# Operands of VectorE moved to PSUM in the edge stages of a graph network

**Profiler page.** How to read it: one execution, slowest core, us unless ns; L and a number is a source line. 1 busy time by engine, 2 the same in 40 slices (tenths; PEclk the granted TensorE clock), 3 DMA queues, 4 the chain that set the end, 5 groups by cost and what they waited for, 6 DMA issues and landing times. The chain is left out here.

```text
span 3542.4 us, 82319 instructions
## 1 busy us (share of the span) xinstructions
PE 3015.2 (85%) x22671; PEld 2267.9 (64%) x22671; DVE 2544.1 (72%) x8331; ACT 2297.3 (65%) x8890; POOL 2128.5 (60%) x2224
## 2 busy tenths in 40 slices
PE   7399999999999874999966499999898989864998
PEld 5266666666666553899954266666666666534998
DVE  6288787888787775344455488888888888784777
ACT  3277676777676632444423389989898888863665
POOL 3577777777777256566631677777777777262000
PEclk9599998999899855999988699999999999956999
DMA  7655555555555266322258555555555555242222
GB/s 182 135 142 136 133 142 135 135 143 134 136 141 129 57 210 177 103 78 78 78 164 230 134 145 144 148 139 141 141 146 140 139 140 139 66 156 79 68 68 66
DMA packets 534216, 460.40 MB, mean 130 GB/s; under 512 B 315117, under 2 KB 457059, under 8 KB 533790
## 3 DMA queue, kind: packets, MB, share of 16 engines
q0 software_dynamic: 90400, 250.88, 25.6%
q1 hardware_dynamic: 442429, 204.60, 23.1%
q10 hardware_dynamic: 960, 0.01, 0.0%
HBM read 378.47 MB, written 76.70 MB: 128 GB/s over the span
## 5 line engine op out<-in xcount | busy, mean ns | idle before, releaser
L902 POOL DMA_INDIRECT e1g<-rows,srcE x832 | 832.3, 1000 | 264.8 <-issue 251.6
L1169 DVE TENSOR_TENSOR acc<-acc,ps 128x384 f32 x1664 | 902.4, 542 | 117.1 <-PE ps L1194 78.5
L902 POOL DMA_INDIRECT e0g<-rows,srcE x832 | 810.2, 974 | 260.8 <-issue 249.9
L1181 ACT ACTIVATE e1msg<-e1g,e1wt 128x32 f32<-128x32 f32 x4160 | 904.0, 306 | 48.4 <-PE ps L1194 43.9
L1181 ACT ACTIVATE e0msg<-e0g,e0wd 128x64 f32<-128x64 f32 x2704 | 688.6, 334 | 79.4 <-PE ps L1194 64.5
L1193 PE MATMUL ps<-e1onehot,e1msg 128*128 128x128 f32 x3328 | 591.8, 302 | 70.9 <-DVE e1msg L1143 35.5
L1193 PE MATMUL ps<-e0onehot,e0msg 128*128 128x128 f32 x3328 | 632.0, 316 | 7.8 <-issue 2.1
L1193 PEld LDWEIGHTS ps<-e1onehot,e1msg 128*128 128x128 f32 x3328 | 452.0, 197 | 177.8 <-DVE acc L1169 102.6
L1193 PEld LDWEIGHTS ps<-e0onehot,e0msg 128*128 128x128 f32 x3328 | 470.9, 205 | 120.0 <-issue 67.2
L1194 PE MATMUL ps<-e0onehot,e0wt 128*4 128x128 f32 x1664 | 337.0, 286 | 0.0
L1194 PE MATMUL ps<-e1onehot,e1wt 128*8 128x128 f32 x1664 | 333.3, 283 | 0.0
(11 more groups left out here) (346 smaller groups left out, 4756.9 us busy)
## 6 DMA issues: line engine op xcount, KB each, us to landing
e0relrow<-rel_rows SPq DMA_DIRECT2D x52, 512.0 KB
e1relrow<-rel_rows SPq DMA_DIRECT2D x52, 512.0 KB
ex_xs<-xs SPq DMA_DIRECT2D x56, 257.0 KB, 2.8
e0g<-rows,srcE POOLq DMA_INDIRECT x832
e0edw<-edst SPq DMA_DIRECT2D x832, 3.0 KB
e1g<-rows,srcE POOLq DMA_INDIRECT x832
e1edw<-edst SPq DMA_DIRECT2D x832, 6.0 KB
t_ya<-yab SPq DMA_DIRECT2D x24, 512.0 KB, 6.9
```

The lines of the kernel that those rows point to most:

```text
L902: nc.gpsimd.indirect_dma_start(g[:, u, j, :], None, k.rows, bass.IndirectOffsetOnAxis(ap=row, axis=0),).then_inc(S(f"gathered{u}"), 16)
L1169: nc.vector.tensor_tensor(window, window, aggr[j % NSLOT], ALU.add).then_inc(S("added"), 1)
L1181: last = nc.scalar.activation(msg[:, j % NSLOT, h * DH:(h + 1) * DH], g[:, u, j, h * DH:(h + 1) * DH], ACT.Copy, scale=weight(u, j)[:, h, :])
```

**Starting point.**

| | us |
|---|---|
| median of three runs | 3535.67 |
| the profiled execution, its own time | 3544.5 |
| span of its profile | 3542.4 |
| busy: TensorE / VectorE / ScalarE / GpSimd | 3015.2 / 2544.1 / 2297.3 / 2128.5 |
| gathers of edge stage 0: first and last start | 113.9 to 1176.5 |
| gathers of edge stage 1: first and last start | 1958.3 to 3043.0 |

**Task.**

```python
e = e_src[src] + e_dst[dst]
e = jnp.where(e >= 0, e, NEG_SLOPE * e)
emax = jax.ops.segment_max(e, dst, num_segments=n)
ex = jnp.exp(e - emax[dst])
denom = jax.ops.segment_sum(ex, dst, num_segments=n)
a = ex / denom[dst] * dist          # second layer: no dist
m = ft[src] * a
out = jax.ops.segment_sum(m, dst, num_segments=n)
```

**Modification.** The iota row that the one-hot comparison reads is copied into bank 7 of PSUM at the start of a stage (as float32; before it was a bfloat16 row in SBUF). The softmax weights of each chunk are copied by VectorE into bank 7, two buffers in turn, and VectorE's own messages read them there; ScalarE and TensorE read the weights in SBUF as before. In stage 0 VectorE waits for its own product ahead of the copy. The rescaling factor moves from bank 7 to bank 5.

```diff
-        psX, psR, psA, psF = ps[0:R, 4, 0:P], ps[:, 5, 0:R], ps[:, 6, 0:R], ps[:, 7, 0:3]
+        psX, psR, psA, psF = ps[0:R, 4, 0:P], ps[:, 5, 0:R], ps[:, 6, 0:R], ps[:, 5, 480:483]
+        psI = ps[:, 7, 2 * P:3 * P]
+        psW = [ps[:, 7, q * P:q * P + R] for q in range(2)]
...
                         nc.vector.tensor_tensor(hj(wd[:, u, :]), hj(wt[:, u, :]), dist, ALU.mult).then_inc(S("weights"), 1)
+                        dve.wait_ge(S("weights"), n)
                     else:
                         dve.sem_inc(S("weights"), 1)
+                    nc.vector.tensor_copy(psW[c % 2], (wd if layer == 0 else wt)[:, u, :]).then_inc(S("weights_ps"), 1)
...
-                nc.vector.tensor_scalar(onehot[:, j % NSLOT, :], k.iota_b[:, :], relc[:, u, j:j + 1], None, ALU.is_equal).then_inc(S("onehot"), 1)
+                nc.vector.tensor_scalar(onehot[:, j % NSLOT, :], psI, relc[:, u, j:j + 1], None, ALU.is_equal).then_inc(S("onehot"), 1)
...
-                                        weight(u, j).to_broadcast([P, H, DH]), ALU.mult).then_inc(S("msg_dve"), 1)
+                                        hj(psW[c % 2])[:, :, j:j + 1].to_broadcast([P, H, DH]), ALU.mult).then_inc(S("msg_dve"), 1)
...
-                        dve.wait_ge(S("weights"), c + 1)
+                        dve.wait_ge(S("weights_ps"), c + 1)
...
+                nc.vector.tensor_copy(psI, k.iota[:, :]).then_inc(S("carry_init"), 1)
```

More of the change, by code:

```diff
@@ L1231, in _ @@
                 nc.vector.memset(frow[:, :], 1.0).then_inc(S("carry_init"), 1)
-                dve.wait_ge(S("carry_init"), 4)
+                dve.wait_ge(S("carry_init"), 5)
                 for name in ("diff", "zz0", "carried", "ce"):
@@ L1257, in _ @@
                 pe.sem_inc(S("expanded"), 4)
-                pe.wait_ge(S("carry_init"), 4)
+                pe.wait_ge(S("carry_init"), 5)
                 scores_before("pe", lambda *x: pe_scores(pe, *x))
@@ L1271, in _ @@
                 act.sem_inc(S("frow"), 1)
-                act.wait_ge(S("carry_init"), 4)
+                act.wait_ge(S("carry_init"), 5)
                 scores_before("act", lambda *x: act_scores(act, *x))
```

**Outcome.** Faster: a run takes 0.52% less time than it did.

The change takes 3534.58 us down to 3519.07 us (medians of five runs each); the ratio is 0.9948, 95% interval 0.9936 to 0.9961. In a second comparison it took 3515.82 us against 3536.74 us, ratio 0.9939 (0.9921 to 0.9958). So it is 15 to 21 us faster; the forecast was 3509 us.

What follows compares the result with a forecast made beforehand. GpSimd's gathers were taken to bound both edge stages; about 25 us off stage 1 and 5 off stage 0, less about 3 us for copies and a wait, gave 3509 us, with 3488 to 3531 eight times in ten.

Steps and rivals of the forecast that it cites:

- The main cause: Edge stages: collisions with VectorE on a shared path into SBUF stretch gathers, 22 us in stage 0, 44 us in stage 1.
- The pace: Both edge stages: 832 gathers of 0.947 us plus 0.30 us between them make a floor of 1038 us per stage.
- Which operation: VectorE's one-hots and messages both stop holding gathers; together about 25 us off stage 1 and 5 off stage 0.
- What stays: Big comparisons, scans and small copies keep stretching gathers: two fifths of stage 1's 44 us, most of stage 0's 22 us.
- The price: VectorE's 104 weight copies and stage 0's wait fall into consumers' 200 us of waiting, costing about 3 us of gain.
- The way to slower: VectorE: slower one-hots 67 us, copies with waits 45 us, nearly all outlasting slack, near 3560 us; chance of slower 0.09.
- The factor's bank: Moving the rescaling factor to another PSUM bank alters no work.

Runs made afterwards that it cites:

- e1g: Not a run: the buffer that GpSimd's indirect gather writes in the timeline row of stage 1, in the kernel before; that gather took 0.96 us.

**Why the prediction came out near, and where it was off.**

**The main cause, shown.** In stage 1 GpSimd's gathers set the pace, and VectorE's messages, which read two operands from SBUF, held up the gathers that began beside them. With the weights copied to PSUM but the messages reading SBUF, stage 1's gathers summed to 831.3 us and the kernel took 3534.7 us; with the messages reading the copies, 810.5 us and 3513.0 us. One operand makes that difference, at the same copies and waits, and the kernel before took 3533 to 3537 us beside them.

The Trainium skill (SBUF — State Buffer, Who interferes with whom) says that a VectorE instruction with two inputs in SBUF contends with a GpSimd instruction that reads SBUF. The traces agree: 54 gathers that began while such a message ran lost 9.5 us in the kernel before, and 72 that began beside a message with one operand in PSUM lost nothing.

**The pace.** The forecast said that gathers, at least 0.946 us each and some 0.30 us apart, set the length of both edge stages. In the main that held: 26 us off the gathers (21 in stage 1, 5 in stage 0) became 15 to 21 us off the kernel, and the gains of the six kernels tried afterwards follow what came off their gathers to within some 6 us, and don't follow the granted clock (0.894 in the kernel of 3513.0 us and in that of 3534.7). It doesn't hold for a stage's end, where the consumers of the last rows set the pace; see the price below.

**Which operation.** The forecast had both changed operations, one-hot and message, stop holding the gathers, and put one sum on both. This step missed: the one-hot's move is not needed. With the weights alone in PSUM the kernel took 3513.0 us, and with the full change 3515.8 us beside it, which the intervals don't tell apart. The one-hot alone in PSUM gave 3521.6 us, since much of the loss came from a one-hot that stopped a gather with a message next in line (12.5 us of stage 1), and either move ends that. For the one-hot this rests on such counts: from PSUM it also runs slower, and no kernel moved its row at an unchanged pace. With both of its inputs in SBUF and the messages reading PSUM, stage 1's gathers rose from 811.5 to 817.6 us and the kernel from 3515.8 to 3520.1.

**What stays.** I estimated that two fifths of stage 1's 44 us of stretching would stay, 18 us; 23 us stayed (811.3 - 788). Gathers met the big comparison of 2048 elements more often than before: by the VectorE instruction running 60 to 170 ns behind a gather's start, 17 stretched gathers with 7.5 us before, 36 with 16.7 us after. Why they did was not tested. Stage 0, with fewer messages on VectorE, gave the 5 us forecast in its gathers, but lost it again at its end in the profiled execution, as shown below.

**The price.** The forecast put 3 us of cost on the copies of the weights and their waits and nothing on the slower one-hot, as if the consumers' waiting for gathers, 200 us, would take up all the rest. The copies and waits by themselves cost nothing that shows: with them made and the messages still reading SBUF the kernel took 3534.7 us against 3533.0, ratio 1.0006 (0.9993 to 1.002). The term that failed is the nothing for the one-hot. Read from PSUM, it holds VectorE's next instruction off for 262 ns from its start, not 196 (medians over the stage), and stage 1 used up its slack: ScalarE's waiting for gathers fell from 115.0 us in 44 waits to 49.1 us in 6, while TensorE's waiting for VectorE's messages rose from 35.5 to 52.6 us. Behind the last gather's start the last accumulation began 46.8 us later before (3089.8 - 3043.0) and 51.8 us later after (3067.4 - 3015.6); with the weights alone in PSUM 47.1 us (3058.6 - 3011.5). So some 5 us are given back at the end of stage 1. These rows are of the accumulation's line (starts, first to last), before, after and with the weights alone:

```profile
L1169 DVE TENSOR_TENSOR acc<-acc,ps x1664: 515/547/603, 160.3 to 3089.8; 128x384 f32 x185
```

```profile
L1173 DVE TENSOR_TENSOR acc<-acc,ps x1664: 515/536/558, 155.3 to 3067.4; 128x384 f32 x185
```

```profile
L1173 DVE TENSOR_TENSOR acc<-acc,ps x1664: 515/546/603, 156.5 to 3058.6; 128x384 f32 x185
```

Stage 0 gave back as much in that execution: its last accumulation began 41.2 us behind its last gather's start before (1217.7 - 1176.5) and 46.5 us after (1212.9 - 1166.4). The same rows for stage 0 alone, before and after:

```profile
L1169 DVE TENSOR_TENSOR acc<-acc,ps x832: 515/554/603, 160.3 to 1217.7; 128x384 f32 x167
```

```profile
L1173 DVE TENSOR_TENSOR acc<-acc,ps x832: 515/535/558, 155.3 to 1212.9; 128x384 f32 x167
```

**The sum.** Measured from the start of a stage's first gather to that of its last accumulation, in one trace of each kernel (us; the measured gain is against the kernel before beside it):

| kernel | stage 0 | stage 1 | off both stages | measured gain |
|---|---|---|---|---|
| before | 1103.8 | 1131.5 | | |
| the change, first comparison | 1104.2 | 1115.4 | 15.7 | 15.5 |
| the change, second comparison | 1101.2 | 1115.3 | 18.8 | 20.9 |
| weights alone in PSUM | 1099.5 | 1109.8 | 26.0 | 23.7 |
| one-hot's row alone in PSUM | 1104.9 | 1116.5 | 13.9 | 15.2 |
| the change, one-hot with two inputs in SBUF | 1107.4 | 1118.2 | 9.7 | 16.6 |
| copies made, messages reading SBUF | 1101.7 | 1132.8 | 0.8 | -1.7 |
| factor's bank alone | 1104.9 | 1130.2 | 0.2 | 1.2 |

So in the traces of the first comparison the 26 us of gathers came to 16 us in the edge stages: 16 in stage 1 and nothing in stage 0. (The two spans, 3542.4 and 3517.9 us, differ by more, as the execution profiled before was 9 us slower than its median; 5.2 us of it lie ahead of the first gather.) The sum fits within 4 us in each row but one: it leaves 7 us of the gain of the two-input one-hot unexplained. Stage 0's length spreads over 3 us among kernels that gained nothing (1101.7 to 1104.9), so how much of its end is the change's doing stays open. What sets the two comparisons 5 us apart is not settled either; single runs of the changed kernel went from 3508.6 to 3519.7 us.

**The way to slower.** The forecast's worst case added 67 us for one-hots and 45 us for copies and waits, nearly all of it to be paid, and ended near 3560 us. These terms, less the 30 us of gain, give above 3600 us, so that figure doesn't follow from them. That case did not come about: some 5 us were paid, at the end of stage 1.

**The factor's bank.** The rescaling factor's move to another bank of PSUM was forecast to alter no work; alone it took 3531.8 us, ratio 0.9994 (0.998 to 1.0008). That held.

**What to carry to other kernels.**

Where GpSimd's indirect gathers set the pace, compare the mean of a gather with its minimum, and look at what VectorE was running when the long ones began: here 26 us of an excess of 67 us in two stages went without touching GpSimd. Then move one operand of the frequent two-input operation out of SBUF, and count what the move costs VectorE: here a copy per chunk of 16 tiles paid, and a slower one-hot per tile bought nothing more. Read the gain from the first gather to the stage's last accumulation, since what the gathers give can be lost behind the last of them. Parts that cure the same collision don't add up, so try each alone.

**What the runs showed of the hardware.**

One-hots and gathers hindered each other only at a gather's two ends. One-hots that began once a gather was under way and ended inside it ran at their usual length: of stage 1's one-hots before the change, 239 began 100 ns or more into a gather and ended inside it, and none of them took over 300 ns. None of the stage's 832 took over 520 ns, though a gather lasts 946. The gather keeps its length too: one that began at 2431.41, 20 ns ahead of a one-hot, took 0.95 us and the one-hot 0.27. The Trainium skill (SBUF — State Buffer, Who interferes with whom) has whoever comes first hold the shared pair for the whole instruction; for these gathers the trace differs, and the measurement decides.

At a gather's end it is the one-hot that is held up. Of stage 1's one-hots in the kernel before, 116 took over 60 ns more than the median, and 114 of them ended 30 to 80 ns behind the end of a gather. Two rows of the timeline before, the gather ending at 2428.59 and the one-hot at 2428.64:

```profile
2427.63 0.96 POOL L902 DMA_INDIRECT e1g<-rows,srcE  x1 [0.30 <-issue]
...
2428.15 0.49 DVE L1140 TENSOR_SCALAR e1onehot<-iota_b,e1relc 128x128 f32<-128x128 bf16 x1
```

With the row in PSUM there were none; as a comparison of two tensors in SBUF there were 5, none at the end of a gather. So in these traces the two forms collide in different places, the single-source one from SBUF at both ends, the two-input one at the start.

That two-input comparison, in float32, took 281 ns in the mean of stage 1, against 302 of the single-source one from a bfloat16 row in SBUF and 338 from PSUM.
